# One tile of rows for three stages, the first stage's last norm done in the second, loads behind the barriers, a signal per load

## The chip, the core and the metric

The kernel runs on one core of a Trainium2 chip. The core has five engines with instruction streams of their own: PE (matmuls), DVE, ACT and POOL (vector work), and SP, which here only issues transfers. They meet through semaphores. The metric is the device time of one execution in microseconds; the kernel before took 4519.09 us (median of three runs, 4514.76 to 4521.05).

## What is computed

Three layers act on `x` of 4 batches, 512 tokens and 512 channels, all float32: a grouped-query cross attention, two RWKV layers one behind the other, and a resampler with an MLP. Cut to what matters here:

```python
# layer 0: attention of x on ctx (32 heads of 16, 8 key heads), then a layer norm
x = out @ Wo + bo + hidden_state
mu, var = mean(x), var(x)                       # per token, over 512 channels
x = (x - mu) * rsqrt(var + 1e-6) * gamma + beta

# layers 1 and 2 (RWKV), each on a batch of 512 tokens
xa = ln(x)
sx = shift(xa) - xa
t = tanh((xa + sx * maa_x) @ maa_w1)            # low rank, five parts
xw, xk, xv, xr, xg = (xa + sx * (maa + t_j @ maa_w2[j]) for five j)
# ... decay, r, k, v, g by weight matmuls; recurrence over tokens; norm; gate; output; feed forward

# layer 3: queries from x ("latents"), keys and values from concat(ctx, x)
h = concat([ctx, latents])
q = latents @ q_w + q_b
kv = h @ kv_w + kv_b
out = softmax(q k / 32, mask) v @ out_w + out_b + latents
out = gelu(rmsnorm(out) @ mlp_w1 + mlp_b1) @ mlp_w2 + mlp_b2 + latents
```

## The kernel before, in words

`program` runs three stages one after the other: `layer0`, `rwkv` (both RWKV layers) and `layer3`. Between them `x` lies in a DRAM scratch `xs`, one megabyte per batch. Each stage allocates its own tiles and semaphores and ends with `sem.zero()`: an all-engine barrier, one clear per semaphore on POOL, and a second all-engine barrier.

**layer0** goes through four batches. The rows of a batch (`l0_x`, four tiles of 128 tokens) take the attention's output; their norm, `normalise_x` on DVE and `finish_x` (beta) on POOL, is done at the start of the next batch, and for the last batch at the stage's end, where SP then stores four pieces and waits for them (`store_x`).

**rwkv** works on eight items (two layers of four batches). One list of events, built by `timeline()`, fixes the program order of every engine: each engine walks the list and issues its own part of every event. Item 0's front (norm, turns, the token mix `xx`, low-rank `lora`, sums `mix`, `rank`, `decay`, weight matmuls) stands at the head of the list, before the recurrence starts. The stage begins with constants (`setup`: POOL's and DVE's small tiles) and a second `sem.zero()`; only then does SP issue loads: the rows of item 0, vectors, states, low-rank weights, the first two 1 MB weights, and the rows `rw_x` for item 0's output projection. Later weights are sent when PE has finished with a buffer.

**layer3** goes through four batches. `setup` issues loads on SP and ACT; four of them (`wk`, `vec`, `wq`, `bv`) share the semaphore `first_loaded`. On PE a batch begins with 16 transposes of the latents (`xnext`, stored in the tile `nz`) into `hT`, then 12 projections of four matmuls (`PROJ`, in turn `wk` on the context half, `wk` on the latent half, `wq`), then the values. DVE adds a bias to each projection into two buffers, ACT and POOL split it into a high and a low part, and SP stores these to DRAM.

In the trace a float32 matmul appears as two instructions, so a projection is eight.

## Time and profile before

| | us |
|---|---|
| median of three runs | 4519.09 |
| profiled execution, its own time | 4518.37 |
| its span, first to last instruction | 4516.6 |
| PE busy | 3837.0 (85%) |
| DVE busy | 2782.5 (62%) |
| POOL busy | 1876.8 (42%) |
| ACT busy | 1468.5 (33%) |

The shares are averages over the three stages: the first ends at about 816 us, the second at about 3000, the third fills the rest. What the borders between them hold is read from the timeline there.

### The profile page before, as it was taken

The page shows a single profiled execution, that of the slowest core. Times are in us where ns is not written, and L with a number is a line of the kernel's source. Part 1 is how long each engine was busy: PE and PEld are TensorE (multiplying, and loading weights), DVE is VectorE, ACT ScalarE, POOL GpSimd, SP SyncE. Part 2 cuts the span into 40 slices and gives each one's busy share as a digit, 9 for nine tenths or more (in the row PEclk, how much of TensorE's full clock was granted, in tenths as well). Part 3 has the DMA queues.
Part 4 walks back from the last instruction along what each step waited for, and adds up shares of the span by engine and source line. Part 5 has one row for each costly group of instructions (what it writes and reads, how often), then busy time and mean ns, then how long its engine had stood idle before and what let it go on. Part 6 is the DMA issues. An engine that isn't in the chain of part 4 may idle for free. (4 is left out here: it accounts for less than half of the span.)

```text
span 4516.6 us, 45281 instructions
## 1 busy us (share of the span) xinstructions
PE 3837.0 (85%) x15488; PEld 1838.0 (41%) x15488; DVE 2782.5 (62%) x4013; ACT 1468.5 (33%) x3068; POOL 1876.8 (42%) x1503
## 2 busy tenths in 40 slices
PE   6988889578888979888888976669999999889988
PEld 3544545233333333333333332234544544544543
DVE  4776868358886777677787778515703821840660
ACT  5675858112211211121111211114612720731550
POOL 1020110249877768687777777613102202201310
PEclk9999999788898979989898977779999999999999
DMA  5041240110011110101111110133113213212311
GB/s 140 10 91 38 62 77 5 67 47 36 21 38 56 56 66 28 64 22 46 47 47 56 38 56 19 38 144 99 47 61 110 57 52 116 58 58 82 82 46 37
DMA packets 89637, 261.58 MB, mean 58 GB/s; under 512 B 14272, under 2 KB 37696, under 8 KB 72512
## 3 DMA queue, kind: packets, MB, share of 16 engines
q1 hardware_dynamic: 68960, 211.72, 14.7%
q0 software_dynamic: 18432, 37.77, 3.6%
q10 hardware_dynamic: 2016, 9.19, 0.5%
q8 instruction: 124, 2.03, 0.2%
q14 instruction: 105, 0.86, 0.1%
HBM read 208.83 MB, written 49.81 MB: 57 GB/s over the span
## 5 line engine op out<-in xcount | busy, mean ns | idle before, releaser
L1365 POOL TENSOR_TENSOR rw_S<-rw_S,rw_recept 128x512 f32<-128x512 f32 x512 | 727.1, 1434 | 355.5 <-DVE rw_S L1110 314.0
L1110 DVE TENSOR_TENSOR_SCAN rw_S<-rw_decay,rw_s,rw_kv 128x512 f32<-128x512 f32 x512 | 831.3, 1647 | 9.1
L1034 PE MATMUL psum<-rw_xf,rw_w 128*128 128x512 f32 x1280 | 609.3, 626 | 6.5 <-DVE rw_xf L1160 4.7
L482 ACT ACTIVATE l_p<-l_nz,l_nmax 128x512 f32<-128x512 f32 x512 | 365.8, 717 | 67.0 <-DVE l_nmax L425 65.5
L1865 ACT ACTIVATE l_p<-l_nz,l_nmax 128x1024 f32<-128x1024 f32 x256 | 294.5, 1150 | 263.1 <-DVE l_nmax L1785 253.1
L1034 PEld LDWEIGHTS psum<-rw_xf,rw_w 128*128 128x128 f32 x1280 | 246.9, 200 | 320.5 <-issue 306.0
L303 PE MATMUL psum<-ident,l_p 128*128 128x128 f32 x2048 | 322.7, 282 | 48.0 <-ACT l_pT L471 44.2
L1104 DVE TENSOR_TENSOR rw_kv<-psum,rw_key 128x1024 f32<-128x1024 f32 x256 | 312.3, 1220 | 66.9 <-PE psum L958 57.6
L1643 PE MATMUL psum<-ident,l_p 128*128 128x128 f32 x2048 | 318.1, 287 | 40.6 <-ACT l_wv L1855 15.7
L1900 POOL TENSOR_TENSOR l_parts<-l_part,l_parts 128x512 fp32r<-128x512 f32 x48 | 60.7, 1265 | 685.4 <-ACT l_parts L1848 685.4
L958 PE MATMUL psum<-rw_value_parts,rw_pick 32*128 32x512 f32 x1024 | 211.4, 495 | 150.8 <-DVE rw_kv L1104 145.9
L425 DVE CUSTOM_DVE_ANT_0 l_nz<-psum,l_mask 128x512 f32<-128x512 f32 x512 | 331.3, 683 | 11.0 <-PE psum L313 7.5
L303 PEld LDWEIGHTS psum<-ident,l_p 128*128 128x128 f32 x2048 | 242.0, 143 | 202.0 <-ACT l_pT L471 116.5
L1643 PEld LDWEIGHTS psum<-ident,l_p 128*128 128x128 f32 x2048 | 232.7, 143 | 212.9 <-DVE l_wv L1767 53.7
L1785 DVE CUSTOM_DVE_ANT_0 l_nz<-psum,l_mb 128x1024 f32<-128x1024 f32 x256 | 310.2, 1214 | 3.1 <-PE psum L1656 2.7
L1834 DVE TENSOR_TENSOR l_att<-psum,l_att 128x512 f32<-128x512 f32 x16 | 9.9, 683 | 420.5 <-PE psum L1725 420.5
L1415 POOL TENSOR_TENSOR rw_xf<-rw_xf,rw_xa 128x512 f32<-128x512 f32 x160 | 246.1, 1563 | 53.0 <-DVE rw_xf L1187 53.0
L1913 POOL DMA_DIRECT2D l_stack<-q_parts x192 | 96.7, 504 | 398.7 <-PE psum L1656 390.5
L313 PE MATMUL psum<-l_ks,l_qs 96*128 96x512 bf16 x512 | 202.2, 398 | 53.8 <-DMA l_qs<-q_parts 27.7
L508 POOL TENSOR_TENSOR l_rest<-l_qf,l_parts 128x512 f32<-128x512 f32 x20 | 23.4, 1168 | 492.0 <-ACT l_parts L461 492.0
L1717 PE MATMUL psum<-l_oT,l_m 128*128 128x512 f32 x512 | 222.8, 597 | 3.4 <-DVE l_oT L1827 3.4
L1725 PE MATMUL psum<-l_part,l_p 128*128 128x512 f32 x512 | 220.8, 593 | 3.1 <-ACT l_p L1891 3.1
(198 smaller groups left out, 6194.8 us busy)
## 6 DMA issues: line engine op xcount, KB each, us to landing
rw_w<-in_rw_w SPq DMA_DIRECT2D x64, 1024.0 KB, 4.8
l_stack<-k_parts POOLq DMA_DIRECT2D x192, 128.0 KB, 2.6
k_parts<-l_parts SPq DMA_DIRECT2D x32, 512.0 KB, 2.8
l_part<-in_l_m SPq DMA_DIRECT2D x32, 512.0 KB, 3.3
l_qs<-q_parts SPq DMA_DIRECT2D x96, 128.0 KB, 4.5
l_stack<-q_parts POOLq DMA_DIRECT2D x192, 64.0 KB, 2.4
rw_xf<-x_scratch SPq DMA_DIRECT2D x8, 1024.0 KB, 6.9
rw_x<-x_scratch SPq DMA_DIRECT2D x8, 1024.0 KB, 4.8
```

Source lines behind the costliest of these rows:

```text
L303: mm = pe_.transpose(ps[:, lt * P:(lt + 1) * P], pr[:, N % (3 * LT), s * P:(s + 1) * P], ident[:, :])
L425: dve_.tensor_tensor_reduce(out=nz[:, N % 3, :], in0=bank[N % 3], in1=mask[:, n % LT, :], scale=-1.0, scalar=3.0e38, op0=ALU.add, op1=ALU. ...
L482: act_.activation(pr[:, N % (3 * LT), :], nz[:, N % 3, :], ACT.Exp, scale=-1.0, bias=nmax[:, n:n + 1], accum_out=den[:, n:n + 1]).then_inc ...
L1034: mm = pe_.matmul(ps, weight[:, k, m * P:(m + 1) * P], x[:, k, :], start=k == 0, stop=k == CT - 1)
L1104: dve_.tensor_tensor(kvb[:, :, :], psum[:, pair % 2 * 2 * BANK:(pair % 2 + 1) * 2 * BANK].rearrange("p (a l) -> p a l", a=2), side["key"][ ...
L1110: dve_.tensor_tensor_scan(S[:, T % SLOTS, 1:L + 1], side["decay"][:, g, :], kvb[:, T % 2, :], s0[:, item % B, g, j:j + 1], ALU.mult, ALU.a ...
L1365: pool_.tensor_tensor(S[:, T % SLOTS, 0:L], S[:, T % SLOTS, 0:L], sides[item % 2]["recept"][:, g, :], ALU.mult).then_inc(sem["rS_ready"], 1)
L1415: pool_.tensor_tensor(x, x, xa[:, c, 1:L + 1], ALU.add).then_inc(sem["mixed"], 1)
L1643: mm = pe_.transpose(ps[:, lt * P:(lt + 1) * P], pr[:, (h * LT + lt) % (2 * LT), s * P:(s + 1) * P], ident[:, :])
L1717: mm = pe_.matmul(bank[(CT + m) % 8], m1[:, k, m * P:(m + 1) * P], nT[:, k, :], start=k == 0, stop=k == CT - 1)
L1785: dve_.tensor_tensor_reduce(out=nz[:, n % 2, :], in0=psum[:, (n % 2) * 2 * BANK:(n % 2 + 1) * 2 * BANK], in1=mb[:, :], scale=-1.0, scalar= ...
L1865: act_.activation(pr[:, n % (2 * LT), :], nz[:, n % 2, :], ACT.Exp, scale=-1.0, bias=nmax[:, n:n + 1], accum_out=den[:, n:n + 1]).then_inc ...
```

## The change

All three stages now use one tile of rows, allocated once for the chip. The last batch's norm of layer 0 is an event `("late", 3)` of the second stage: DVE does statistics, inverse root and scaling, POOL adds beta, SP stores the batch as one transfer and then loads item 0's rows into the same tile. Gamma and beta are loaded a second time, into a gate tile that is written only later. `rwkv` no longer has a barrier of its own after `setup`: DVE's last constant raises `own_ready`, for which PE, ACT and POOL wait, and SP's loads follow the first stage's barrier directly. The last store of `rwkv` is not waited for before the barrier; a chip-wide semaphore guards the first reload of the rows in `layer3`. There each early load has a semaphore of its own, the context is loaded ahead of the latents, the first projection of batch 0 is issued ahead of the transposes, and four later loads (`bo`, `b2`, `wo`, `m1`) are issued by ACT after its copies of the latents.

```diff
@@ layer0
-        xin = sb("l0_x", [P, LT, C])
+        xin = chip.rows
...
-            else:
-                store_x(b)
-                sp_.wait_ge(sem["x_stored"], B * LT * 16)
...
             if b == B - 1:
-                normalise_x(b)
+                dve_.wait_ge(sem["x_summed"], B * LT)
...
-            if b == B - 1:
-                finish_x(b)
@@ timeline
-    order.in_order(norm_units("front", 0) + front_units(0) + [("split", 0, 0)] + norm_units("front", 1), -1)
+    front = front_units(0)
+    low_rank = front.index(("lora", 0, 0))
+    order.in_order(norm_units("front", 0) + front[:low_rank] + [("late", 3)] + front[low_rank:] + [("split", 0, 0)] + norm_units("front", 1), -1)
@@ rwkv
-        xw = sb("rw_x", [P, LT, C])
+        xw = chip.rows
...
+        gamma, beta = (sides[1]["gate"][:, i, :] for i in range(2))
...
-            chain.step(dve_.memset(dT[:, :], 0.0))
-            sem.zero()
+            dve_.memset(dT[:, :], 0.0).then_inc(sem["own_ready"], 1)
...
             load_lora(0)
+            for dst, src in ((gamma, t["l0_gamma"]), (beta, t["l0_beta"])):
+                sp_.dma_start(dst, src.partition_broadcast(P)).then_inc(sem["affine_loaded"], 16)
             send_weights()
+            sp_.wait_ge(sem["late_ready"], LT)
+            sp_.dma_start(xs[B - 1], xw[:, :, :]).then_inc(sem["late_stored"], 16)
+            sp_.wait_ge(sem["late_stored"], 16)
             sp_.dma_start(xw[:, :, :], xs[0]).then_inc(sem["x_loaded"], 16)
...
-                    if item + 1 < ITEMS:
+                    if item + 1 == ITEMS:
+                        sp_.dma_start(xs[item % B], xw[:, :, :]).then_inc(chip.sem["last_stored"], 16)
+                    else:
...
-            sp_.wait_ge(sem["x_stored"], 16 * ITEMS)
...
         def pe():
+            pe_.wait_ge(sem["own_ready"], 1)
...
         def dve():
+            def late_norm():
+                v, y, u, out = (rstd_scratch[:, i, :] for i in range(4))
+                for m in range(LT):
+                    chain.step(dve_.bn_stats(stats[:, m, :], xw[:, m, :]))
...
+                rsqrt_start(dve_, chain, mv[:, :, 1], (v, y, u), 1e-6)
+                for last in (None, None, out):
+                    rsqrt_iterate(dve_, chain, last, (v, y, u))
+                chain.settle()
+                dve_.wait_ge(sem["affine_loaded"], 2 * 16)
+                for m in range(LT):
+                    chain.step(dve_.tensor_scalar(xw[:, m, :], xw[:, m, :], mv[:, m, 0:1], out[:, m:m + 1], ALU.subtract, ALU.mult))
+                    chain.settle()
+                    dve_.tensor_tensor(xw[:, m, :], xw[:, m, :], gamma, ALU.mult).then_inc(sem["late_scaled"], 1)
...
+            def late_rows():
+                pool_.wait_ge(sem["affine_loaded"], 2 * 16)
+                for m in range(LT):
+                    pool_.wait_ge(sem["late_scaled"], m + 1)
+                    pool_.tensor_tensor(xw[:, m, :], xw[:, m, :], beta, ALU.add).then_inc(sem["late_ready"], 1)
@@ layer3
-        att = sb("l3_att", [P, LT, C])
+        att = chip.rows
...
         def setup():
+            sp_.dma_start(hT[:, :, 0:L], t["cT"][0]).then_inc(sem["hT_loaded"], 16)
+            act_.dma_start(wk[:, :, :], t["l3_wk"]).then_inc(sem["wk_loaded"], 16)
             sp_.dma_start(xnext, xs[0]).then_inc(sem["xnext_loaded"], 16)
-            act_.dma_start(wk[:, :, :], t["l3_wk"]).then_inc(sem["first_loaded"], 16)
-            sp_.dma_start(hT[:, :, 0:L], t["cT"][0]).then_inc(sem["hT_loaded"], 16)
-            act_.dma_start(vec[:, :], t["l3_vec"]).then_inc(sem["first_loaded"], 16)
-            sp_.dma_start(wq[:, :, :], t["l3_wq"]).then_inc(sem["first_loaded"], 16)
-            sp_.dma_start(bv[:, :], t["l3_bv"].partition_broadcast(P)).then_inc(sem["first_loaded"], 16)
+            act_.dma_start(vec[:, :], t["l3_vec"]).then_inc(sem["vec_loaded"], 16)
+            sp_.dma_start(wq[:, :, :], t["l3_wq"]).then_inc(sem["wq_loaded"], 16)
+            sp_.dma_start(bv[:, :], t["l3_bv"].partition_broadcast(P)).then_inc(sem["bv_loaded"], 16)
...
+            if b == 0:
+                pe_.wait_ge(sem["wk_loaded"], 16)
+                pe_.wait_ge(sem["hT_loaded"], 16)
+                project(0)
             pe_.wait_ge(sem["xnext_loaded"], 16 * (b + 1))
...
             for c in range(CT):
                 act_.wait_ge(sem["latent_mm"], b * CT + c + 1)
                 act_.activation(hT[:, c, L:NK], bank[CT + c], ACT.Copy).then_inc(sem["latent_ready"], 1)
+            if b == 0:
+                for dst, src in ((bo[:, :], t["l3_bo"].partition_broadcast(P)), (b2[:, :], t["l3_b2"].partition_broadcast(P)),
+                                 (wo[:, :, :], t["l3_wo"]), (m1[:, :, :], t["l3_m1"])):
+                    act_.dma_start(dst, src).then_inc(sem["later_loaded"], 16)
```

`project(i)` is the body of the projection loop; for batch 0 it waits for `wq_loaded` where it uses `wq`. DVE waits for `vec_loaded` ahead of the projections' bias and for `bv_loaded` ahead of the values.

On DVE at the first border, before. `l_x` are the rows, `l_stats` the norm's statistics; L866 to L886 are the second stage's constants, L1173 the token mix of item 0, L1187 its low-rank sums.

```order
L450 TENSOR_TENSOR l_x<-psum,l_x 128x512 x4
L360 BN_STATS l_stats<-l_x 128x6 x4
L363 BN_AGGR l_mv<-l_stats 128x2 x4
...
L375 TENSOR_TENSOR l_x<-l_x,l_gamma 128x512
L866 COPY rw_places<-headsum 128x8
...
L886 MEMSET rw_dT 128x512
L1134 BN_STATS rw_stats<-rw_xf 128x6 x4
...
L1173 SCALAR_TENSOR_TENSOR rw_xf<-rw_sx,rw_vec,rw_xa 128x512 x4
L1187 SCALAR_TENSOR_TENSOR rw_xf<-psum,rw_vec,rw_sx 128x512 x20
```

After; the rows are now named `rows`, the statistics of the late norm stand at L1104, the gate tile at L1117 holds gamma, L1199 is the token mix and L1213 the low-rank sums.

```order
L448 TENSOR_TENSOR rows<-psum,rows 128x512 x4
L869 COPY rw_places<-headsum 128x8
...
L889 MEMSET rw_dT 128x512
L1160 BN_STATS rw_stats<-rw_xf 128x6 x4
...
L1199 SCALAR_TENSOR_TENSOR rw_xf<-rw_sx,rw_vec,rw_xa 128x512 x4
L1104 BN_STATS rw_stats<-rows 128x6 x4
L1107 BN_AGGR rw_mv<-rw_stats 128x2 x4
...
L1115 TENSOR_SCALAR rows<-rows,rw_mv,rw_scratch 128x512
L1117 TENSOR_TENSOR rows<-rows,rw_gate 128x512
L1213 SCALAR_TENSOR_TENSOR rw_xf<-psum,rw_vec,rw_sx 128x512 x20
```

The norm of the last batch has left the place ahead of the constants and stands between the token mix and the first low-rank sum of item 0.

On PE at the second border, before: L1032 is the last weight matmul of the second stage, L1605 the transposes of the latents, L1618 the projections.

```order
L1032 MATMUL psum<-rw_w,rw_xa 128x512 x16
L1605 MATMUL psum<-ident,l_nz 128x128 x16
L1618 MATMUL psum<-l_hT,l_wk 128x512 x8
L1618 MATMUL psum<-l_hT,l_wq 128x512 x4
L1618 MATMUL psum<-l_hT,l_wk 128x512 x8
```

After; L1648 is `project`, L1659 the transposes.

```order
L1042 MATMUL psum<-rw_w,rw_xa 128x512 x16
L1648 MATMUL psum<-l_hT,l_wk 128x512 x4
L1659 MATMUL psum<-ident,l_nz 128x128 x16
L1648 MATMUL psum<-l_hT,l_wk 128x512 x4
L1648 MATMUL psum<-l_hT,l_wq 128x512 x4
L1648 MATMUL psum<-l_hT,l_wk 128x512 x8
```

One projection, four matmuls on the context half, has moved ahead of the transposes.

On SP at the second border, before: the last store of the rows, then the loads of the third stage (`l_nz` holds the latents).

```order
L931 DMA x_scratch<-rw_x 128x2048
L1549 DMA l_nz<-x_scratch 128x2048
L1551 DMA l_hT<-in_cT 128x4x512
L1553 DMA l_wq<-in_l_wq 128x2048
L1554 DMA l_bv<-in_l_bv 128x512
L1555 DMA l_wv<-in_l_wv 128x2048
```

After:

```order
L939 DMA x_scratch<-rows 128x2048
L1588 DMA l_hT<-in_cT 128x4x512
L1590 DMA l_nz<-x_scratch 128x2048
L1592 DMA l_wq<-in_l_wq 128x2048
L1593 DMA l_bv<-in_l_bv 128x512
L1594 DMA l_wv<-in_l_wv 128x2048
```

The load of the context stands first, that of the latents behind it.

## Rows read from the trace of the kernel before

**Rows 1.** The page's first line: the span and its instructions.

```profile
span 4516.6 us, 45281 instructions
```

**Rows 2.** Timeline, first border: start, us, engine, line, operation, out<-in, count, [idle before].

```profile
815.10 0.69 DVE L450 TENSOR_TENSOR l_x<-psum,l_x 128x512 f32<-128x512 f32 x1 [2.74 <-PE psum L351]
...
821.20 0.55 DVE L372 TENSOR_SCALAR l_x<-l_x,l_mv,l_rstd 128x512 f32<-128x512 f32 x1
...
827.21 1.63 DVE L375 TENSOR_TENSOR l_x<-l_x,l_gamma 128x512 f32<-128x512 f32 x1
...
828.92 1.26 POOL L502 TENSOR_TENSOR l_x<-l_x,l_beta 128x512 f32<-128x512 f32 x1 [0.62 <-DVE l_x L375]
```

**Rows 3.** SP's two barriers there: duration ns, first and last start.

```profile
L81 SPq DRAIN  x2: 7/7/7, 832.9 to 839.9; - x2
...
L81 SPq EVENT_SEMAPHORE  x2: 17/17/17, 835.7 to 843.0; - x2
```

**Rows 4.** Timeline, start of the second stage.

```profile
839.10 0.48 DVE L886 MEMSET rw_dT<- 128x512 f32 x1
...
843.11 0.32 SPq L900 DMA_DIRECT2D rw_xf<-x_scratch  x1
...
847.97 2.47 DVE L1134 BATCH_NORM_STATS2 rw_stats<-rw_xf 128x6 f32<-128x512 f32 x4 [8.38 <-DMA rw_xf<-x_scratch]
...
850.38 1.15 SPq L896 DMA_DIRECT2D rw_w<-in_rw_w  x2
...
857.52 4.96 DVE L1173 SCALAR_TENSOR_TENSOR rw_xf<-rw_sx,rw_vec,rw_xa 128x512 f32<-128x512 f32 x4 [3.37 <-POOL rw_sx L1409]
...
862.59 10.14 PE L1053 MATMUL psum<-rw_xf,rw_w 128*128 128x512 f32 x16 [4.71 <-issue]
...
874.63 6.76 DVE L1187 SCALAR_TENSOR_TENSOR rw_xf<-psum,rw_vec,rw_sx 128x512 f32<-128x512 f32 x8 [12.14 <-PE psum L1042]
...
875.46 9.14 POOL L1415 TENSOR_TENSOR rw_xf<-rw_xf,rw_xa 128x512 f32<-128x512 f32 x8 [14.18 <-DVE rw_xf L1187]
```

**Rows 5.** Windows: stretch, length, busy time of PE, PEld, DVE, ACT, POOL, PEclk, DMA.

```profile
862.00:866.00 4.00, 3.41 (x4) 1.51 (x5) 0.49 (x1) 0.00 (x0) 0.00 (x0) 0.50 0.16 66
...
866.00:869.20 3.20, 3.20 (x6) 1.10 (x5) 0.00 (x0) 0.00 (x0) 0.00 (x0) 0.61 0.00 0
...
960.00:2900.00 1940.00, 1611.30 (x5211) 671.31 (x5211) 1486.28 (x1296) 336.52 (x704) 1481.35 (x946) 0.87 0.12 43
```

**Rows 6.** Timeline, second border.

```profile
2999.55 0.33 SPq L931 DMA_DIRECT2D x_scratch<-rw_x  x1
...
3006.95 0.33 SPq L1549 DMA_DIRECT2D l_nz<-x_scratch  x1
...
3014.19 3.68 PE L1605 MATMUL psum<-ident,l_nz 128*128 128x128 f32 x16 [16.81 <-DMA l_nz<-x_scratch]
...
3030.57 9.77 PE L1618 MATMUL psum<-l_hT,l_wk 128*128 128x512 f32 x16 [12.70 <-DMA l_bv<-in_l_bv]
...
3040.17 3.60 PE L1618 MATMUL psum<-l_hT,l_wq 128*128 128x512 f32 x8
```

**Rows 7.** SP's barrier at the second border.

```profile
L81 SPq DRAIN  x1: 7/7/7, 3003.7 to 3003.7; - x1
...
L81 SPq EVENT_SEMAPHORE  x1: 17/17/17, 3006.9 to 3006.9; - x1
```

**Rows 8.** Loads of 3000 to 3040: queue, count, KB, us from issue to landing.

```profile
l_wk<-in_l_wk ACTq DMA_DIRECT2D x1, 1024.0 KB, 7.6
...
l_hT<-in_cT SPq DMA_DIRECT2D x1, 1024.0 KB, 12.2
...
l_bv<-in_l_bv SPq DMA_DIRECT2D x1, 256.0 KB, 21.6
```

**Rows 9.** Timeline, PE between the third stage's first and second batch.

```profile
3400.87 1.91 PE L1605 MATMUL psum<-ident,l_nz 128*128 128x128 f32 x16
...
3403.70 7.11 PE L1618 MATMUL psum<-l_hT,l_wk 128*128 128x512 f32 x16 [0.92 <-ACT l_hT L1839]
```

More of the change, by code:

```diff
@@ L59, in __init__ @@
         self.headsum = top.enter_context(nc.sbuf_tensor("headsum", [P, HPT], F32))
+        self.rows = top.enter_context(nc.sbuf_tensor("rows", [P, LT, C], F32))
         self.xs = nc.dram_tensor("x_scratch", (B, P, LT, C), F32, kind="Internal").ap()
@@ L744, in __init__ @@
                     self.count("kv_ready", e[1] // 2)
+            elif kind == "late":
+                continue
             elif kind in ("spread", "read", "first"):
@@ L1090, in dve @@
         def dve():
-            chain = Chain(dve_, sem["dve_step"])
+            def late_norm():
[4 more added lines that the diff above has]
+                for m in range(LT):
+                    chain.step(dve_.bn_aggr(mv[:, m, :], stats[:, m, :]))
+                chain.settle()
+                rsqrt_start(dve_, chain, mv[:, :, 1], (v, y, u), 1e-6)
+                for last in (None, None, out):
+                    rsqrt_iterate(dve_, chain, last, (v, y, u))
+                chain.settle()
+                dve_.wait_ge(sem["affine_loaded"], 2 * 16)
+                for m in range(LT):
+                    chain.step(dve_.tensor_scalar(xw[:, m, :], xw[:, m, :], mv[:, m, 0:1], out[:, m:m + 1], ALU.subtract, ALU.mult))
+                    chain.settle()
+                    dve_.tensor_tensor(xw[:, m, :], xw[:, m, :], gamma, ALU.mult).then_inc(sem["late_scaled"], 1)
             def recur(T):
@@ L1209, in dve @@
             for e in events:
-                if e[0] == "recur":
+                if e[0] == "late":
+                    late_norm()
+                elif e[0] == "recur":
                     recur(e[1])
@@ L1227, in act @@
         def act():
+            act_.wait_ge(sem["own_ready"], 1)
             def first(a):
@@ L1356, in pool @@
             chain = Chain(pool_, sem["pool_step"])
+            pool_.wait_ge(sem["own_ready"], 1)
+            def late_rows():
+                pool_.wait_ge(sem["affine_loaded"], 2 * 16)
+                for m in range(LT):
+                    pool_.wait_ge(sem["late_scaled"], m + 1)
+                    pool_.tensor_tensor(xw[:, m, :], xw[:, m, :], beta, ALU.add).then_inc(sem["late_ready"], 1)
             def recur(T):
@@ L1435, in pool @@
             for e in events:
-                if e[0] == "recur":
+                if e[0] == "late":
+                    late_rows()
+                elif e[0] == "recur":
                     recur(e[1])
@@ L1580, in sp @@
                 sp_.wait_ge(sem["out_stored"], 16 * b)
+            else:
+                sp_.wait_ge(chip.sem["last_stored"], 16)
             sp_.dma_start(att[:, :, :], xs[b]).then_inc(sem["x_loaded"], 16)
@@ L1601, in pe, with project @@
         def pe(b):
+            def project(i):
+                m, half = PROJ[i]
+                w, o = (wq, L) if half is None else (wk, half * L)
+                if b == 0 and half is None:
+                    pe_.wait_ge(sem["wq_loaded"], 16)
+                if i >= 8:
+                    pe_.wait_ge(sem["qf_ready"], b * NP + i - 7)
+                for k in range(CT):
+                    mm = pe_.matmul(bank[i % 8], w[:, k, m * P:(m + 1) * P], hT[:, k, o:o + L],
+                                    start=k == 0, stop=k == CT - 1)
+                mm.then_inc(sem["proj_mm"], 1)
+            if b == 0:
+                pe_.wait_ge(sem["wk_loaded"], 16)
+                pe_.wait_ge(sem["hT_loaded"], 16)
+                project(0)
             pe_.wait_ge(sem["xnext_loaded"], 16 * (b + 1))
@@ L1607, in pe @@
             pe_.wait_ge(sem["latent_ready"], (b + 1) * CT)
-            pe_.wait_ge(sem["hT_loaded"], 16 * (b + 1))
             if b:
+                pe_.wait_ge(sem["hT_loaded"], 16 * (b + 1))
                 pe_.wait_ge(sem["out_ready"], b * LT)
-            else:
-                pe_.wait_ge(sem["first_loaded"], 4 * 16)
-            for i, (m, half) in enumerate(PROJ):
-                w, o = (wq, L) if half is None else (wk, half * L)
-                if i >= 8:
-                    pe_.wait_ge(sem["qf_ready"], b * NP + i - 7)
-                for k in range(CT):
-                    mm = pe_.matmul(bank[i % 8], w[:, k, m * P:(m + 1) * P], hT[:, k, o:o + L],
-                                    start=k == 0, stop=k == CT - 1)
-                mm.then_inc(sem["proj_mm"], 1)
+                project(0)
+            for i in range(1, NP):
+                project(i)
             pe_.wait_ge(sem["wv_loaded"], 16 * (b + 1))
```

21 lines of the change are left out of this document (11 added, 10 removed).

## The prediction

> **What bounds the kernel now.** I read the page first, then the timeline around the places where one stage ends and the next begins, then the barriers, the loads and the granted clock there. Inside the stages nothing is edited, and their order of work stays as it was, so the forecast is a sum over the two borders, each followed to the first instruction from which the old sequence runs on unchanged. The reader is to see that the engines stand almost idle at both.
>
> First border. The last row sum of the first stage ends at 815.10 + 0.69 = 815.79. The norm of that batch then runs on DVE until 827.21 + 1.63 = 828.84, POOL adds beta until 828.92 + 1.26 = 830.18 [rows 2], four stores go out and are waited for, and SP reaches the second half of the first barrier at 832.9; the release comes at 835.7 [rows 3]. DVE builds its constants until 839.10 + 0.48 = 839.58, a second barrier goes from 839.9 to 843.0, and only at 843.11 is the first load issued; the norm of item 0 starts at 847.97 [rows 3, 4]. That is 32.2 us between the last sum and the first useful work.
>
> Second border. The last store is issued at 2999.55, SP reaches the barrier at 3003.7 after its landing, the release is at 3006.9, and the loads start at 3006.95 [rows 6, 7]. The transposes start at 3014.19. The projections could follow, but start at 3030.57, and the row names what ended that wait: the load of `l_bv`, one of four that share a signal; it landed 21.6 us after its issue [rows 6, 8].
>
> **First border, step by step.** Removed from the path: the norm, beta, stores and their wait, and one barrier of two. After the change DVE arrives at 815.79. From the end of the last memset to the arrival in the second barrier took 839.9 − 839.58 = 0.3, and arrival to release in the first barrier 835.7 − 832.9 = 2.8 [rows 3, 4]; its clears stay at 37. So the release comes at 815.8 + 0.3 + 2.8 = 818.9 and the first load about 819.0 instead of 843.11: everything up to the mix of item 0 starts 24.1 us earlier. The constants now run beside this load: they ended 839.58 − 835.7 = 3.9 after the release, the load needs 847.97 − 843.11 = 4.9. That cover is 1.0 us thick; without it the excess alone would be paid. The new waits of PE, ACT and POOL on the constants end at the same point, before their first operands exist. The loads behind the first keep their order and distance, so the constants that ACT and POOL wait for move by the same 24.1 us.
>
> Added: the late norm, on DVE between the mix of item 0 and its first low-rank sum. The mix ends at 857.52 + 4.96 = 862.48, the next DVE instruction starts at 874.63: a gap of 12.15 in which DVE waits for PE and ACT [rows 4]. The norm lasted 828.84 − 815.79 = 13.05, POOL's beta included as a neighbour. Behind it on DVE stand the first low-rank sums, and PE waits for them. So they come 13.05 − 12.15 = 0.9 late; POOL's last beta ended 830.18 − 815.79 = 14.4 after the norm began, and its next addition stood 875.46 − 862.48 = 13.0 behind the mix, hence 1.4. I take 1.1.
>
> Two bounds for this term. If gamma and beta came late: they are issued where the weights stood, about 850.38 − 24.1 = 826.3 [rows 4]; the slowest broadcast of the trace landed after 21.6 [rows 8], at 847.9. They are wanted 821.20 − 815.79 = 5.4 into the norm [rows 2], at 862.48 − 24.1 + 5.4 = 843.8, so the upper end is 4.1 us more. I take nothing, since that slow row stood beside 4 MB of another queue and this one does not. Below: 862 to 866 ran at granted clock 0.50 (the lower level, 1.2 GHz) and 866 to 869.2 at 0.61, a mixture with the upper [rows 5]. Were PE at 2.4 GHz there, the low-rank sums would be ready some 3 us earlier, but the late norm would then still occupy DVE. So nothing is gained; with more time at the lower level it is hidden altogether, and PE pays up to 3.5 us instead.
>
> SP now waits for the late rows, stores 1 MB, waits, and loads 1 MB before it serves the third weight. The late rows are done at 838.4 + 14.4 = 852.8, the two transfers some 10 us on, and until then PE has the rest of the low-rank matmuls and its first weight before it frees a buffer, so this is taken at nothing; the rows loaded are wanted only in the output projection of item 0. Net: 24.1 − 1.1 = 23.0 us.
>
> **Second border.** Without the wait for the store SP arrives at 2999.55 + 0.33 + 0.3 = 3000.2. The barrier took 3.2 for 38 clears [rows 7]; 43 make 3.6. Release 3003.8, so 3.1 us earlier. Now `hT` is first on SP and `wk` first on ACT, and PE needs just these for the first projection. In the old order the first load of each queue, 1 MB each, landed after 3014.19 − 3006.95 = 7.2 and 7.6, and `hT`, second on SP, after 12.2 [rows 6, 8]. I take 7.7 for the pair, with 4.9 (a first load almost alone, rows 4) and 12.2 as ends; the places on the queues decide, and they are those of the 7.6. The first projection then starts at 3011.5. Two took 3040.17 − 3030.57 = 9.6, and the next, at full clock, 3.60 with its drain [rows 6]; with 3.4 for the second without it, the first, on a cold engine, took 6.2: done at 3017.7. The latents, 1 MB behind the pair on SP, have these 6.2 us more to land. Transposes on a warm engine to the next projection: 3403.70 − 3400.87 = 2.8 [rows 9], so 3020.5; with 3.5 for the second projection the third starts at 3024.0 instead of 3040.17. Gain 16.2 us, the 3.1 included.
>
> What is late next: `wq` follows the latents on SP and must be there by 3024.0, 19 us after its issue; `bv`, which stood behind it and beside 5 MB of the other queue, was there 21.6 after [rows 8], and that queue now holds little until the latents are copied. `bv` itself is asked for only after twelve projections. The four big ACT loads are now issued after the latents' copies, some 2 us of issue ahead of ACT's first split; PE has eight banks and asks for the second of DVE's results first at its ninth projection, 20 us on. The 4 MB then lie beside the first stores of parts; if those are starved like `bv` until the 4 MB have landed, about 14 us, the same banks cover it.
>
> **The sum.** 23.0 + 16.2 − 0.2 (three more clears at the end, 0.07 each by rows 7) = 39.0. The profiled execution took 4518.37 around a span of 4516.6 [rows 1], 0.72 below the median 4519.09: 4479.4 on its scale, 4480 on the median's.
>
> **Rivals.**
>
> (a) `hT` is slow by its own layout, not by its place: it lands after 12.2 even as the first. For it speaks that it is written in pieces a quarter as long as the latents'; against it, that it was queued behind 1 MB. The first projection starts at 3016, and 4.5 us of the gain go: 4484.6.
>
> (b) More: the clock rises early in the first projection and the pair lands after 4.9; 2.8 + 2.7 more, 4475.
>
> (c) The split burst restarts cold: PE waits 0.92 for the copies of the latents between the transposes and the second projection; if it then fell to 1.2 GHz, the second would take 6.2 instead of 3.5, hence 4483. Against it: behind the same 0.92 in the next batch two projections took 7.11 [rows 9], against 9.77 for the cold pair [rows 6]. The Trainium skill (TensorE: Matmul & The Clock Gate, section HAM oscillation) states the rule that speaks for it: waits between bursts return the engine to the lower clock, and each burst pays again. By that rule the sum would be 36, by the row it is 39; the trace does not show it at a wait this short.
>
> (d) Less at the first border: gamma late by 4.1 and the cold stretch longer by 3.5, together with (a): 4492.
>
> (e) Slower: the second stage is granted less clock. It had 0.87 on average over 1940 us with PE busy for 1611 [rows 5]; PE is its fullest engine, so time at the lower level is paid there at half. To lose the 39 us, 78 us more must fall to 1.2 GHz, a mean of 0.85; that is the point from which the change loses. A mean of 0.84 would be 116 us more at 1.2 GHz and 58 lost: 4538. For it: the mean is close to that point. Against: its instructions and their order are untouched, and three runs lie within 6.3 us although nothing holds the clock's changes to the same instants.
>
> (f) The change doesn't do what it says, because the path at either border is held by something not moved: the order of instructions shows the norm behind the mix and the projection ahead of the transposes, so only a load could, as in (a).
>
> **Chances.** Forecast 0.58, (a) 0.17, (b) 0.09, (c) 0.05, (d) 0.06, (e) 0.03, (f) 0.02. The range must take in (a), (b) and (c) and the forecast with 3 us of run-to-run spread: 4473 to 4490. About 9 us, 0.2%, is what a measurement of this kernel can tell from no change. All cases but (e) and part of (f) lie beyond it on the faster side: faster 0.95, same 0.02, slower 0.03.
>
> **What would show it.** Right: one barrier at 816 to 819, the item's norm near 824, the late norm beside the low-rank matmuls and DVE's first low-rank sum about 851.5, the second stage's first chunk 23 us earlier; the second border's loads about 27 us earlier by the clock of the trace than 3006.95 (23.0 + 3.1), the first projection 7 to 8 us behind them, the transposes after it in about 2 us, and no PE wait in twelve projections. Wrong: a DVE wait for gamma, a first projection released by `hT` more than 10 us after its issue, a PE wait for `wq`, a wait at the ninth projection, or a granted clock of the second stage off 0.87 by more than 0.01.

## The result and the profile after

The changed kernel took 4479.89 us, the median of six runs (4475.86 to 4484.25), the kernel before 4517.12 us in six runs beside it (4514.76 to 4521.05). The ratio is 0.9918, 95% interval 0.9905 to 0.9931: 37.2 us less by these medians; the forecast was 4480 us, 39 less than the median of before at hand then. The profiled execution is the fastest of the six.

The page's first line after (compare [rows 1]):

```profile
span 4474.1 us, 45234 instructions
```

The first border, the timeline of the changed kernel (start, length, engine, line, operation; compare [rows 2, 4]):

```profile
813.06 0.69 DVE L448 TENSOR_TENSOR rows<-psum,rows 128x512 f32<-128x512 f32 x1 [2.74 <-PE psum L349]
816.98 0.32 SPq L902 DMA_DIRECT2D rw_xf<-x_scratch  x1
...
820.32 0.48 DVE L889 MEMSET rw_dT<- 128x512 f32 x1
821.96 2.47 DVE L1160 BATCH_NORM_STATS2 rw_stats<-rw_xf 128x6 f32<-128x512 f32 x4 [1.16 <-DMA rw_xf<-x_scratch]
...
831.72 4.97 DVE L1199 SCALAR_TENSOR_TENSOR rw_xf<-rw_sx,rw_vec,rw_xa 128x512 f32<-128x512 f32 x4 [3.43 <-POOL rw_sx L1446]
836.60 2.46 DVE L1104 BATCH_NORM_STATS2 rw_stats<-rows 128x6 f32<-128x512 f32 x4
836.78 10.04 PE L1063 MATMUL psum<-rw_xf,rw_w 128*128 128x512 f32 x16 [4.71 <-issue]
...
849.49 6.14 DVE L1213 SCALAR_TENSOR_TENSOR rw_xf<-psum,rw_vec,rw_sx 128x512 f32<-128x512 f32 x8
...
866.12 4.46 PE L1044 MATMUL psum<-rw_xf,rw_w 128*128 128x512 f32 x10
```

SP's one barrier there (compare [rows 3]): arrival and release.

```profile
L82 SPq DRAIN  x1: 7/7/7, 814.1 to 814.1; - x1
L82 SPq EVENT_SEMAPHORE  x1: 17/17/17, 816.9 to 816.9; - x1
```

One barrier is left; the constants end at 820.80, 1.16 us before the load lets the norm of item 0 begin. The late norm runs beside the low-rank matmuls, and the low-rank sums (L1213) follow it with no idle time: DVE, not PE, now sets their start.

The second border, from the last store to the third projection (compare [rows 6]), and below it the loads (compare [rows 8]):

```profile
2973.44 0.33 SPq L939 DMA_DIRECT2D x_scratch<-rows  x1
2977.46 0.66 SPq L1588 DMA_DIRECT2D l_hT<-in_cT  x1
2977.47 0.34 ACTq L1589 DMA_DIRECT2D l_wk<-in_l_wk  x1
...
2986.74 6.71 PE L1648 MATMUL psum<-l_hT,l_wk 128*128 128x512 f32 x8 [15.46 <-DMA l_hT<-in_cT]
2993.28 1.91 PE L1659 MATMUL psum<-ident,l_nz 128*128 128x128 f32 x16
...
2996.04 3.70 PE L1648 MATMUL psum<-l_hT,l_wk 128*128 128x512 f32 x8 [0.84 <-ACT l_hT L1888]
...
2999.57 3.60 PE L1648 MATMUL psum<-l_hT,l_wq 128*128 128x512 f32 x8
```

```profile
l_hT<-in_cT SPq DMA_DIRECT2D x1, 1024.0 KB, 9.1
l_wk<-in_l_wk ACTq DMA_DIRECT2D x1, 1024.0 KB, 4.8
l_nz<-x_scratch SPq DMA_DIRECT2D x1, 1024.0 KB, 10.9
```

No projection waits for `l_bv` any more; the first waits for `l_hT`, and the transposes follow it without a wait.

Where the time went. The chain of the profiled executions is cut at five events that every kernel here has: the end of the last row sum of the first stage, the first big weight matmul of the second, the issue of its last store, the third projection of the third stage and the same projection of its next batch. The first column runs from the start of the span to that end and the last to the end of the span; the others are differences between these instants, in us:

| kernel | last row sum | border 1 | between | border 2 | batch 0 | rest |
|---|---|---|---|---|---|---|
| before | 815.79 | 75.29 | 2108.47 | 40.62 | 370.47 | 1105.96 |
| changed | 813.75 | 52.37 | 2107.32 | 26.13 | 368.09 | 1106.44 |
| first_border | 814.46 | 52.25 | 2108.36 | 40.78 | 370.42 | 1106.73 |
| second_border | 815.43 | 74.35 | 2107.42 | 26.19 | 368.19 | 1106.12 |
| one_signal | 816.55 | 52.21 | 2110.11 | 30.83 | 370.22 | 1106.68 |
| early_big | 813.54 | 52.25 | 2109.21 | 26.60 | 370.83 | 1106.47 |
| swapped | 814.05 | 52.34 | 2107.49 | 30.80 | 370.23 | 1106.29 |
| pair_alone | 816.85 | 52.24 | 2108.24 | 24.03 | 370.14 | 1106.30 |
| quarters | 815.45 | 52.27 | 2109.20 | 22.42 | 368.15 | 1107.11 |
| recept_quarters | 815.61 | 50.94 | 2107.89 | 24.29 | 370.08 | 1106.89 |
| recept_warm | 816.06 | 47.95 | 2107.54 | 26.13 | 368.11 | 1106.31 |
| recept_warm_quarters | 815.58 | 49.69 | 2108.45 | 24.16 | 370.07 | 1106.95 |

The borders gave 22.9 and 14.5, together 37.4, close to the 37.2 of the medians. The spans differ by 42.5; the other 5.1 lie before, between and behind the borders, in columns that differ by up to 3.3 us among kernels that are equal there. Each row is one profiled execution.

Of the 14.5 us at the second border, 3.4 come before the loads: they are issued 4.0 us behind the last store instead of 7.4 (2977.46 - 2973.44 and 3006.95 - 2999.55 in [rows 6]), since the store's landing is no longer waited for.

### The profile page after: what moved, and what is told of

The parts are those of the page before. It is cut to its first block and busy times, and to the rows that moved or that the text cites. A ratio compares the mean times of both kernels' runs of the same rounds, so it can differ in the third digit from the quotient of the medians.

```text
span 4474.1 us, 45234 instructions
## 1 busy us (share of the span) xinstructions
PE 3832.6 (86%) x15488; PEld 1835.9 (41%) x15488; DVE 2781.7 (62%) x4012; ACT 1468.3 (33%) x3068; POOL 1874.6 (42%) x1503
## 3 DMA queue, kind: packets, MB, share of 16 engines
q10 hardware_dynamic: 2016, 9.19, 0.6%
## 5 line engine op out<-in xcount | busy, mean ns | idle before, releaser
L1883 DVE TENSOR_TENSOR rows<-psum,rows 128x512 f32<-128x512 f32 x16 | 9.9, 683 | 418.8 <-PE psum L1772 418.8
```

## The experiments

Five of the kernels below were run once: `one_signal` took 4488.34 us, `early_big` 4480.72, `swapped` 4483.02, `pair_alone` 4479.57 and `quarters` 4476.35. Single runs of the changed kernel lie up to 8.4 us apart, so what these five show is read from their timelines.

**Each border alone.** `first_border` keeps the new first border and has the old third-stage loads, signals and order, with the last store waited for; `second_border` is the kernel before with the new second border.

```
 first_border, against the changed kernel:
+ sp_.wait_ge(chip.sem["last_stored"], 16)      # in the second stage
- pe_.wait_ge(sem["wk_loaded"], 16) ... project(0)
+ pe_.wait_ge(sem["first_loaded"], 4 * 16)      # all projections behind it
...
 second_border, against the kernel before:
  the third stage of the changed kernel, and
+ sp_.dma_start(xs[item % B], xw).then_inc(chip.sem["last_stored"], 16)
```

> The first border as changed, the second as before (old order of loads, one signal, the last store waited for). Theory: the two borders are independent terms of a sum, 23.0 us at the first and 14.5 us at the second, as the two traces give them from the last row sum to the first weight and from the last add to the third projection. So this kernel takes 4517.1 - 23.0 = 4494 us (4490 to 4498), with the first weight about 52 us behind the last row sum of the first stage and the third projection about 41 us behind the last add. Rival: the gain hangs on both together (for instance because the second stage gets another granted clock when it starts earlier, 0.87 no more); then this one is off by more than 4 us, or its middle stretch from the first weight to the last add differs from 2107 us by more than 3 us.

> The second border as changed (order of loads, a signal per load, projection ahead of the transposes, the last store waited for later), the first as before. Theory of the sum: 4517.1 - 14.5 = 4502.6 us (4499 to 4506), with the first load 4.1 us behind the last add, the first projection about 13.4 us and the third about 26.2 us behind it. Rival: the gain of the second border needs the first; then the third projection stands elsewhere than 25 to 27.5 us behind the last add.

Measured: 4496.99 us (ratio 0.9954, 0.9942 to 0.9967) and 4498.68 us (0.9962, 0.9948 to 0.9975). Each interval holds the expected gain. The second time lies 4 us below the expected one and 0.3 below its range; in the profiled execution batch 0 was 2.3 us shorter than before, border 1 0.9 us and the stretch between the borders 1.1 us, all at places that the edit doesn't touch. In border 1, 52.25 with the change and 75.29 without; in border 2, 26.19 and 40.62. So each border keeps its gain without the other. The rival that they hang together is refuted.

**The shared signal put back.**

```
- pe_.wait_ge(sem["wk_loaded"], 16)
+ pe_.wait_ge(sem["first_loaded"], 4 * 16)
  pe_.wait_ge(sem["hT_loaded"], 16)
  project(0)
```

> The changed kernel with one edit undone: the four loads of the keys' weights, the vectors, the queries' weights and the values' bias share one signal again, and the first projection waits for all four; order of the loads and the late place of the four big ones stay. Theory: the bias, last of the four, landed 12.8 us behind the first load where the context of batch 0 landed after 9.1. The first projection waits for the bias, 3.5 to 4 us longer, and so does all behind it: third projection 30 us behind the last add instead of 26.2. Rival: the signals are what the gain of this border comes from, since the old row named the bias as the end of the wait after 21.6 us; then the first projection is 8 us or more later.

In its timeline the first projection is again ended by the bias:

```profile
2982.89 0.66 SPq L1588 DMA_DIRECT2D l_hT<-in_cT  x1
...
2998.13 5.45 PE L1646 MATMUL psum<-l_hT,l_wk 128*128 128x512 f32 x8 [21.43 <-DMA l_bv<-in_l_bv]
```

It starts 15.2 us behind the first load instead of 9.3, 6.0 us later. The expectation had 3.5 to 4, because it counted the bias's 12.8 us from the first load; they count from its own issue, 2 us later. The third projection comes 4.7 us later in border 2, since the first one was 1.3 us shorter here. That is the clock: a granted clock of 0.50 is the lower level, 1.2 GHz ("cold" below), 1.00 the upper, 2.4 GHz ("warm"), and the first projection starts cold behind its wait. In the six kernels that issue it first, load the pair whole and have no dummy work, it took from 5.16 us (`pair_alone`) to 6.54 (changed kernel) to the first transpose; the clock rose about 3 us behind its start in the former and about 6 in the latter. So border 2 alone can differ by 1.4 us with no edit behind it. The separate signals are worth 4.7 us here, about a third of the border's gain. The order of the loads and the place of the projection were not undone singly.

**The four big loads put back to the head.**

```
+ for dst, src in ((bo, ...), (b2, ...), (wo, ...), (m1, ...)):   # in setup
+     act_.dma_start(dst, src).then_inc(sem["later_loaded"], 16)
```

> The changed kernel with one edit undone: the scalar engine's four loads (two biases, 1 MB and 4 MB of weights) are issued at the head of the third stage again. Theory: the pair of the first projection stands ahead of them on its queues, so the context lands 9 to 12.2 us after its issue and the first projection moves by 0 to 3 us; the queries' weights are slowed to 15 to 20 us, but are wanted only 22 us after the first load. Third projection 26 to 29.5 us behind the last add. The stores of parts no longer stand beside the 4 MB, so the first ones take less than the 14.0 us that they took, and from the third projection to the first masked scores it still takes 65.8 us, because eight banks of TensorE had covered that. Rival: the late place is what frees the loads; then the queries' weights end a wait of TensorE, and the third projection comes 32 us or more behind the last add. Second rival: the slow stores had cost something; then the 65.8 become less.

The loads of this kernel there:

```profile
l_hT<-in_cT SPq DMA_DIRECT2D x1, 1024.0 KB, 10.1
...
l_wq<-in_l_wq SPq DMA_DIRECT2D x1, 1024.0 KB, 18.0
...
l_bv<-in_l_bv SPq DMA_DIRECT2D x1, 256.0 KB, 26.1
```

Border 2 takes 26.60, 0.5 us more: the context lands 1.0 us later, and the first projection is 0.5 shorter. The late place of 4 MB frees the other loads (the queries' weights land after 18.0 against 12.8 us, the bias after 26.1 against 12.8), but with a signal per load nobody waits for those. What the late place costs is covered too: in the changed kernel the stores of parts hold ACT up for 14.24 us,

```profile
3015.43 0.63 ACT L1901 ACTIVATE l_parts<-l_part 128x512 fp32r<-128x512 f32 x1 [14.24 <-DMA k_parts<-l_parts]
...
3033.91 27.63 PE L1672 MATMUL psum<-l_wv,l_hT 128*128 128x512 f32 x64
```

here for 9.45 us, and PE runs gapless in both: the value matmuls start 34.34 us behind the third projection in the changed kernel (3033.91 - 2999.57) and 34.33 in this one, and from the third projection to the first masked scores it takes 65.8 us in both. The first stores had been expected to take less than 14 us here, no longer standing beside the 4 MB. They did take less, but beside the 4 MB they stood all the same: these landed only 26.8 us after their issue.

**Why the context takes 9.1 us.** First the two loads on each other's queues.

```
- sp_.dma_start(hT, cT[0]);   act_.dma_start(wk, l3_wk)
+ act_.dma_start(hT, cT[0]);  sp_.dma_start(wk, l3_wk)
```

> The changed kernel, with the first loads of the third stage on each other's queues: the keys' weights first on SP, the context of batch 0 first on ACT. In the changed kernel the weights (ACT) landed 4.8 us and the context (SP) 9.1 us after the issue, both 1 MB. Theory of the queue: the context is slow because SP's queue holds 3.25 MB behind it and ACT's hardly anything; then the weights take about 9 us here and the context about 5, and the first projection starts about where it did (13.3 us behind the last store's issue, within 1 us). Rival, the layout: the context is written in pieces a quarter as long as those of the weights; then it still takes about 9 us on ACT and the weights about 5 on SP.

```profile
l_wk<-in_l_wk SPq DMA_DIRECT2D x1, 1024.0 KB, 4.9
l_hT<-in_cT ACTq DMA_DIRECT2D x1, 1024.0 KB, 15.0
l_nz<-x_scratch SPq DMA_DIRECT2D x1, 1024.0 KB, 8.0
l_wq<-in_l_wq SPq DMA_DIRECT2D x1, 1024.0 KB, 10.8
```

Neither expectation holds: the weights stay fast on SP, so it is not the queue, but the context takes 15.0 and not 9. It was overtaken by nearly four times its bytes, 1 MB each of keys' weights, latents and queries' weights, the bias and most of the values' weights; the matrices and the latents are written in pieces of 8 KB where its own are 2 KB. That ratio fits DMA engines that take a piece from either queue in turn; no view here shows the turns themselves, so this is argued and not shown.

Then with what stands behind the context held back.

```
  act_.dma_start(wk, l3_wk).then_inc(sem["wk_loaded"], 16)
+ sp_.wait_ge(sem["hT_loaded"], 16)
  sp_.dma_start(xnext, xs[0])
```

> The changed kernel, with SP waiting for the landing of the context of batch 0 before it issues the latents and what follows them. Theory: the 9.1 us are a share, since the latents and the queries' weights ran beside it; with only the pair and 0.27 MB on the way, 2 MB at the 400 to 430 GB/s that the changed kernel's trace shows there take about 5 us, so the context lands 6 to 7.5 us after its issue, and the first projection starts 1.5 to 3 us earlier than 13.3 behind the last store's issue. The latents are issued 6 to 7 us later, land about 5 us on, and the third projection stays within 2 us of 26.1. Rival: the context is slow in itself (its pieces), and still takes 8.5 us or more.

```profile
l_hT<-in_cT SPq DMA_DIRECT2D x1, 1024.0 KB, 8.4
l_wk<-in_l_wk ACTq DMA_DIRECT2D x1, 1024.0 KB, 4.8
l_nz<-x_scratch SPq DMA_DIRECT2D x1, 1024.0 KB, 4.8
```

8.4 us lies between the two, 0.1 from the rival's. What stands behind costs 0.7 us by these two profiles; but with the changed kernel's loads the context landed after 9.1, 9.3, 9.6 and 10.5 us (changed kernel, `second_border`, `one_signal` and, further down, `recept_warm`), so that 0.7 is not clear of the scatter. My 5 us for 2 MB had left out that the traffic starts slowly, as the windows from the issue on show (length, busy of PE, PEld, DVE, ACT, POOL, granted clock, DMA share, GB/s):

```profile
2981.35:2983.35 2.00, 0.00 (x0) 0.00 (x0) 0.64 (x2) 0.00 (x0) 0.00 (x0) 0.50 0.41 70
2983.35:2986.16 2.81, 0.00 (x0) 0.00 (x0) 0.00 (x0) 0.00 (x0) 0.00 (x0) 0.50 0.97 401
2986.16:2988.85 2.69, 0.00 (x0) 0.00 (x0) 0.00 (x0) 0.00 (x0) 0.00 (x0) 0.50 1.05 385
```

The weights land at 2986.16. By then 0.14 + 1.13 = 1.27 MB had moved, of which the weights are 1.05, so the context had got about 0.2 MB. Behind that the rate stays at 385 GB/s: the rival's "slow in itself" doesn't hold either. The context is not slow, it is served last, and ends when the 2.4 MB of pair, key mask and vectors are through. Border 2 became 24.03, 2.1 shorter than in the changed kernel: the projection started 0.7 us sooner and was 1.4 us shorter by the clock, and the latents, alone then, landed in 4.8 us and were still in time.

**The pair in quarters.**

```
- sp_.dma_start(hT[:, :, 0:L], ...);  act_.dma_start(wk, ...)
+ for k in range(CT):
+     sp_.dma_start(hT[:, k, 0:L], ...).then_inc(part[k], 16)
+     act_.dma_start(wk[:, k, :], ...).then_inc(part[k], 16)
...
+ pe_.wait_ge(part[k], 2 * 16)     # before matmul k of the first projection
```

> The changed kernel, with the pair of the first projection loaded in four quarters of 256 KB each per queue, and each of the first four matmuls waiting for its own two quarters. Theory: the first projection then runs beside its loads; its first quarter lands after about 3 us, the last pair after about 9, and on a cold engine (6.5 us for four) it ends about 11 us after the first issue instead of 15.8, so the third projection comes 4 us earlier unless the latents, still 11 us after their issue, end the next wait. Rival: the engines serve all pieces side by side, so that the first quarter lands as late as the last, and nothing is gained; six more issues make it 1 to 2 us slower.

```profile
2980.94 2.08 SPq L1589 DMA_DIRECT2D l_hT<-in_cT  x4
...
2984.87 2.08 PE L1651 MATMUL psum<-l_hT,l_wk 128*128 128x512 f32 x2 [10.11 <-DMA l_wk<-in_l_wk]
2987.67 5.54 PE L1651 MATMUL psum<-l_hT,l_wk 128*128 128x512 f32 x6 [0.72 <-DMA l_wk<-in_l_wk]
2993.05 1.91 PE L1660 MATMUL psum<-ident,l_nz 128*128 128x128 f32 x16
```

The first matmul starts 3.9 us behind the first issue, and border 2 takes 22.42, 3.7 us less, as expected. Now both tiles travel in pieces of 2 KB, and the waits end on `l_wk`: the context no longer comes last (5.4 us for a quarter of it, 6.7 for one of the weights, medians of four). That speaks for the pieces again, though the edit changes both their size and the number of loads. The 3.7 us are those of one profile; the two later kernels with quarters show about half of it.

**The late norm at another place, with the quarters.**

```
- low_rank = front.index(("lora", 0, 0))
+ low_rank = front.index(("mix", 0, RECEPT, 0))
...
+ if (item, w) == (0, W_K):      # SP: wait, store and load of the rows moved here
```

> As with the quarters, and the late norm moved from between the mix of item 0 and its low-rank sums to ahead of the mix of the receptance, where VectorE waited 17.3 us and GpSimd 16.0 in the changed kernel beside the first big matmuls; the store of the rows and their load move behind the third weight's load. Theory: the late norm is then hidden wholly, and the low-rank sums come 1.1 us sooner behind the last row sum (34.5 instead of 35.6), the first big weight matmul likewise (51.2 instead of 52.3); with the quarters' 4 us it makes 4475 (4471 to 4479). Rival: the 14.4 us of the late norm don't fit, the receptance's mix comes late and TensorE waits at its matmul, up to 10 us, so that it takes 4480 or more.

```profile
850.10 6.76 DVE L1214 SCALAR_TENSOR_TENSOR rw_xf<-psum,rw_vec,rw_sx 128x512 f32<-128x512 f32 x8 [11.66 <-PE psum L1053]
...
863.99 2.46 DVE L1105 BATCH_NORM_STATS2 rw_stats<-rows 128x6 f32<-128x512 f32 x4
...
881.35 3.33 DVE L1214 SCALAR_TENSOR_TENSOR rw_xf<-psum,rw_vec,rw_sx 128x512 f32<-128x512 f32 x4 [4.26 <-PE psum L1053]
```

The sums wait for PE again (11.66 us), border 1 takes 50.94 instead of 52.27, and the receptance's sums still wait 4.26 us for PE: the late norm is hidden. That is 1.3 us less, with low-rank matmuls of 9.66 us; as PE now sets the start of the sums, the difference depends on its clock. The time is 4474.53 us (ratio 0.9906, 0.9889 to 0.9922), 4475 expected. That these agree so closely is partly luck, since the borders of the profile give 3.3 us and not the 5.1 of the sum. At border 2 half of the quarters' gain was missing (24.29): the transposes took 3.16 us instead of 1.91, at a granted clock of 0.59 (1.00 in `quarters`). The projection ahead of them was interrupted by waits of 0.19 and 0.63 us for its quarters, and its clock stayed at 0.50 to the end.

**The clock at the borders.** Dummy transposes in three waits of PE, with the late norm at the receptance, without and with the quarters.

```
+ for i in range(30):     # ahead of item 0's transposes; 28 ahead of its low-rank matmuls;
+     pe_.transpose(ps[:, 0:P], ident, ident)     # 48 (with quarters 28) ahead of the first projection
```

> The changed kernel with the late norm ahead of the receptance's mix (as in the run before, without the quarters), and TensorE given dummy transposes of the identity in three of its waits: 30 ahead of the first transposes of the second stage, 28 ahead of its low-rank matmuls, 48 ahead of the first projection of the third stage. Theory: those waits are followed by work at the lower clock (transposes 3.65 us where warm ones took 1.91, low-rank matmuls 10.04 where sixteen of 128x512 took 7.1, first projection 6.71 where the second took 3.5), and the dummy work keeps the clock up. First border: from the last row sum to the first big matmul 50.9 - 1.7 - 2.9 = 46.3 us. Second: third projection 26.1 - 3.2 = 22.9 us behind the last store's issue. The time is 4480 - 1.4 - 4.6 - 3.2 = 4471 us (4467 to 4475). Rival: the dummy work doesn't raise the clock in time and pushes the real work back, or the real work starts cold again after the remaining wait; then the border takes as long as in the changed kernel or 1 to 4 us more.

> The same, with the pair of the first projection in quarters as well, and 28 dummy transposes ahead of the first projection instead of 48. Theory: at the second border the quarters' 3.7 us and the clock's 3.2 us overlap, because the latents, 1 MB behind the pair, land 11.9 us behind the first load's issue whatever TensorE does, and the transposes need them; so the third projection comes 22 to 23 us behind the last store's issue and not 26.1 - 3.7 - 3.2 = 19.2. Time 4471 us (4467 to 4475), the same as without the quarters. Rival: the gains add up, 19 to 20 us and 4467 us.

From the first one's timeline:

```profile
830.52 2.25 PE L1022 MATMUL psum<-ident,rw_xf 128*128 128x128 f32 x16 [2.06 <-DVE rw_xf L1182]
...
838.40 7.25 PE L1070 MATMUL psum<-rw_xf,rw_w 128*128 128x512 f32 x16 [2.35 <-DVE rw_xf L1206]
...
2975.62 7.91 PE L1661 MATMUL psum<-ident 128*128 128x128 f32 x48 [6.23 <-PEq L82]
...
2986.18 5.37 PE L1655 MATMUL psum<-l_hT,l_wk 128*128 128x512 f32 x8 [2.65 <-DMA l_hT<-in_cT]
```

Border 1 took 47.95, 3.0 less than 50.94 and not 4.6: the transposes end 1.3 us earlier, but DVE and POOL between them and the low-rank matmuls keep their own time, and these started only 0.6 us earlier. Border 2 stayed at 26.13: the context landed 10.5 us after its issue in this run. The dummy work did raise the granted clock, to 1.00 from 2981.1 on, and it held through the remaining wait of 2.65 us; but from 2987.6 to 2990.5 it was 0.50 again, for most of the projection. Its 5.37 us (3.5 when warm) are no less than the 5.33 of `pair_alone`, which had no dummy work, so none of it shows as a gain here.

From the second one's timeline, the end of the first projection:

```profile
2983.49 1.13 PE L1658 MATMUL psum<-l_hT,l_wk 128*128 128x512 f32 x2
...
2989.04 1.53 PE L1658 MATMUL psum<-l_hT,l_wk 128*128 128x512 f32 x2 [1.10 <-DMA l_wk<-in_l_wk]
2990.37 3.24 PE L1669 MATMUL psum<-ident,l_nz 128*128 128x128 f32 x16
```

With the quarters border 2 took 24.16: the dummy work held the first matmul back to 5.8 us behind the first issue (3.9 in `quarters`), and behind waits of 0.54, 0.53 and 1.10 us the clock fell to 0.50, so that the transposes were cold (3.24 us). Border 1 took 49.69, with the low-rank matmuls at 8.95 us behind a wait of 2.34, where the first run had 7.25 behind 2.35. The gains don't add up, as expected, but the 22 to 23 were missed, and what the dummy work gives differs from one profile to the other. Times: 4474.89 us (0.9909, 0.9894 to 0.9924), just inside the expected range, and 4475.73 us (0.9908, 0.9891 to 0.9924), outside it. These and `recept_quarters` lie 4.2 to 5.4 us below the changed kernel's median, but their intervals overlap with its own, and they can't be told from each other.

## Why the prediction was right, and where a term was off

- **The time, 4480 forecast, 4479.89 measured.** That these agree to 0.1 us is luck. The median of before was 4517.12 in six runs, 2.0 below the 4519.09 of three from which the forecast subtracted, and the gain was 37.2, 1.8 below the forecast one: the two errors cancel. What bears the forecast is that the two borders give 22.9 and 14.5, and that nothing inside the stages moved beyond scatter.
- **First border, 23.0 forecast, 22.9 measured.** The release came 816.9 - 813.75 = 3.2 us behind the last row sum (3.1 forecast), the mix of item 0 ended 23.8 earlier (24.1), the cover of the constants was 1.16 (1.0), and the late norm took 0.8 of that back (1.1), 22.9 being left. Against `recept_quarters`, which hides it, the norm cost 1.3. Gamma and beta, issued at 824.28 and 824.67, were waited for by nobody, so that bound of 4.1 us was not needed.
- **That DVE would hide the clock there** held: in the seven kernels with the late norm at this place border 1 is 52.21 to 52.37, though the low-rank matmuls took from 8.75 to 10.12 us. Where the norm is elsewhere the clock passes through: 75.29 with 10.14 and 74.35 with 9.19.
- **Second border, 16.2 forecast, 14.5 measured; the failed step is "I take 7.7 for the pair ... the places on the queues decide".** The projection started 9.3 us behind the issue, 1.6 more. The row of 7.6 was one of two loads with equal pieces, which ended together (7.2 and 7.6); a place at the head does not give that to an unequal pair. Here the weights land after 4.8 us, and the context, with its small pieces, ends last: after 8.4 us with nothing behind it on its queue, 9.1 to 10.5 with the latents behind it. That is near rival (a), at a third of its price. That the pieces decide is argued from `swapped`, `pair_alone` and `quarters`; a run that changes nothing but their size is missing. Next to it, the first projection took 6.54 us to the transposes (6.2 forecast, 0.3 more). The barrier took 2977.4 - 2974.2 = 3.2 us with its 43 clears, not 3.6, so that the loads came 0.2 sooner behind the store: 16.2 - 1.6 - 0.3 + 0.2 = 14.5. The price of 0.07 per clear, from which the 3.6 and the last 0.2 of the sum were taken, stands in none of the rows: 37 clears took 2.8 [rows 3], 38 took 3.2 [rows 7], and 43 took 3.2.
- **Rival (c)**, a cold restart behind the 0.84 us wait, didn't occur: the second projection took 3.53 us to the third, as in the warm row. In the two kernels with dummy work the clock did fall again: behind 2.65 us of waiting in `recept_warm`, and in `recept_warm_quarters` behind matmuls scattered among waits. The Trainium skill (TensorE: Matmul & The Clock Gate, section HAM oscillation) says that waits for loads between bursts, some 3 to 5 us in its case, send the engine back to the lower clock, so that each burst pays again. The traces agree for those two places (a projection of 5.37 us that takes 3.5 warm, transposes of 3.24 us that take 1.91) and show no such price behind 0.84 us of waiting in the changed kernel. That wait is shorter than those of the page's case, which the prediction's reading of the page left out.
- **Rival (e)**: the stretch from 960 to the end of the second stage kept its granted clock of 0.87.

```profile
960.00:2877.00 1917.00, 1599.45 (x5178) 665.15 (x5177) 1466.28 (x1278) 333.87 (x699) 1464.37 (x935) 0.87 0.12 43
```

- **What is late next**: the queries' weights and the bias were in time; the starved stores came as forecast (14 us), and the eight banks covered them. Rivals (b) and (d) did not occur either: the context landed after 9.1 us and not 4.9, and gamma came in time. The sign "about 27 us earlier" for the loads should have read 26.1 by its own sum (23.0 + 3.1); 26.3 were measured, without the 3.2 us by which the work ahead was shorter with no edit behind it.
- **The profiled execution's surplus** of 5.1 us has no edit behind it. The 2.4 in batch 0 is the clock of one place: behind a wait of 5.7 us ahead of the MLP, the granted clock is 0.50 (the lower level, 1.2 GHz) in all twelve kernels. Three windows from there, before and then after (length, busy of PE, PEld, DVE, ACT, POOL, granted clock, DMA):

```profile
3283.17:3285.17 2.00, 1.83 (x9) 1.86 (x10) 0.73 (x2) 0.00 (x0) 0.00 (x0) 0.50 0.04 8
...
3287.17:3291.17 4.00, 3.34 (x4) 1.51 (x5) 0.60 (x1) 0.00 (x0) 0.00 (x0) 0.50 0.72 249
3291.17:3293.17 2.00, 2.00 (x5) 0.91 (x4) 1.04 (x2) 0.00 (x0) 0.00 (x0) 0.81 0.99 404
```

```profile
3242.57:3244.57 2.00, 1.99 (x10) 2.00 (x11) 0.76 (x2) 0.00 (x0) 0.00 (x0) 0.50 0.03 8
3244.57:3246.57 2.00, 1.33 (x8) 1.09 (x6) 1.90 (x3) 0.00 (x0) 0.00 (x0) 0.78 0.00 0
3246.57:3250.57 4.00, 3.69 (x9) 1.78 (x10) 0.25 (x1) 0.00 (x0) 0.00 (x0) 1.00 0.87 308
```

The same instructions regain the upper level between 5 and 6 us sooner in the second than in the first. Batch 0 takes 368.1 to 368.2 in four of the twelve kernels, where the level is back within 4 us, and 370.1 to 370.8 in eight, where it takes 8 to 9. Six of the eight have the new second border or a variant of it as well. Why one kernel's profile shows the one and not the other is open: each was profiled once.

## What to carry to other kernels

At a stage border, follow each engine from its last needed event to the first instruction of the old sequence, and add up barriers, loads and waits there; here the two borders added as separate terms, to within 2 us of 39. A signal shared by several loads is as slow as the last of them: splitting it was worth more here (4.7 us) than moving the bulky load away (0.5, within the scatter). Before pricing a first load by its place on a queue, compare its piece size with what runs beside it and add up the bytes that must be through before it ends, and consider letting the first matmuls wait for quarters.

## What the runs showed of the hardware that was not expected

- Two loads of 1 MB issued within 0.01 us on two queues landed after 9.1 us (pieces of 2 KB) and 4.8 us (8 KB); with the queues exchanged the first took 15.0 us and the second 4.9.
- Stores of 0.5 MB issued behind a load of 4 MB on another queue made ACT, which refills their buffer, wait 14.24 us, and 9.45 us where that load had been issued 15 us sooner.
- The granted clock was back at the upper level about 3 us behind the same wait in four profiles and 8 to 9 us behind it in eight, with the same code; the batch took 368.1 to 368.2 us in the four and 370.1 to 370.8 in the eight.
- With 2.4 MB on two queues (`pair_alone`), 70 GB/s moved in the first 2.0 us behind the issue, 401 while the 8 KB pieces of one load and the 2 KB pieces of the other were on the way, and 385 when the 8 KB pieces were through.
